# A three-layer tower on one core: maxima of the scores, token operands and prologue rearranged, and products that nobody reads added

## The diff under test

- FFN: the maxima taken during an FFN go from 16 to 20, three scores in each of the first four steps, and VectorE's `hidden_low(k)` stands before the maxima of its step. `hidT`'s high part has three buffers instead of two. Four further maxima (20 to 23) are taken before the loop of the attention.
- Token operands: the qg, ev and mix products of the next sequence but one stand at the end of the FFN instead of at the start of the attention; ScalarE's copies and VectorE's mix split move with them.
- Prologue: GpSimd's small fills stand before the splits of the weights; `q_stack` and `k_stack` are filled by ScalarE; VectorE's `selections()` stands behind the first mix split, the one-hots of sequence 1 before the qk splits; the mix products stand among the ev products.
- `keep_busy(n, count)` multiplies a constant into bank n, which nobody reads: 22 before the first `turn_tok`, 12 before the first scores, and 14 in the last sequence before its wait for `h_normed`.

```diff
+FFN_MAX = MG + 4
-ONE_BANK = 10
-EARLY = MG + 2
+ONE_BANK = 12
-RING = 2
+RING_H, RING_L = 3, 2
...
 # gpsimd
+            pool.memset(v_ext[:, :, :, HD:VW], 0.0).then_inc(v_set, 1)
+            pool.wait_ge(v_set, 1)
+            pool.memset(v_ext[:, :, :, HD:HD + 1], 1.0).then_inc(v_set, 1)
+
+            for c in range(2):
+                pool.memset(f32(sel1[c][:, :]), 0.0).then_inc(sel_zeroed, 1)
+                pool.memset(f32(sel2[c][:, :]), 0.0).then_inc(sel_zeroed, 1)
+                pool.memset(f32(w2[c][:, :, D:WX]), 0.0).then_inc(ffn_set, 1)
             for n, (dst, at, width, load) in enumerate(SPLITS):
...
-            pool.memset(f32(q_stack[0:MAXROW, :, :]), 0.0).then_inc(stacks_set, 1)
-            pool.memset(f32(k_stack[0:STK, :, :]), 1.0).then_inc(stacks_set, 1)
...
-            first("v_made", NT)
+            seq_waits(pool, 0, 1)("hot_made", NT)
...
 # scalar: fills of q_stack at the start, of k_stack after the first token operands
+            act.activation(q_stack[0:MAXROW, :, :].rearrange("p s n -> p (s n)"),
+                           iota_free[0:MAXROW, 0:1].broadcast_to([MAXROW, SLOTS * GH * T]), ACT.Copy)\
+                .then_inc(stacks_set, 1)
...
 # vector, prologue
-            for n in range(len(SPLITS)):
+            for n in range(3):
                 weight_low(n)
...
             for j in range(ND):
                 mix_low(first, j)
+            weight_low(3)
+            selections()
...
+            dve.wait_ge(idx_in, 32)
+            for j in range(ND):
+                one_hotT(j)
+            for i in range(NT):
+                one_hot(i, 1)
             dve.wait_ge(small_loaded, 16 * 6)
...
 # vector, FFN
-                if more:
-                    max_of(wait_next, 0)
-                hidden_low(0)
-                for k in range(1, NH):
+                for k in range(NH):
+                    hidden_low(k)
                     if more:
-                        for n in (2 * k - 1, 2 * k):
+                        for n in (range(3 * k, 3 * k + 3) if k < 4 else range(4 + 2 * k, 6 + 2 * k) if k < NH - 1 else ()):
                             max_of(wait_next, n)
-                    hidden_low(k)
...
 # tensor
+            def keep_busy(n, count):
+
+                for _ in range(count):
+                    pe.matmul(bank[n], toep[0][:, 0:P], toep[0][:, :], start=True, stop=True)
+
+            keep_busy(2, 22)
             pe.wait_ge(split_l, ND + 3)
             turn_tok(first)
...
+            second("hotT_made", ND)
+            for j in range(ND):
+                tok_queries(second, j)
+            first("qk_l", 1)
+            for i in range(NT):
+                ev_product(second, i)
+            first("v_made", NT)
             first("qk_l", 2)
-            for n in (2, 3):
-                qk_product(n)
-            first("v_made", NT)
+            keep_busy(7, 12)
             for n in range(MG):
                 scores_for_max(0, 0, n, True)
+                if n in (2, 6):
+                    second("ev_made", 3 + n // 6)
+                if n in (2, 4, 6, 8):
+                    qk_half(2 + (n - 2) // 4, (n - 2) // 2 % 2)
+                if n in (10, 12):
+                    mix_product(second, (n - 10) // 2, MIX_FIRST)
...
+                else:
+                    keep_busy(3, 14)
+
                 wait("h_normed", 1)
...
-                for k in range(NH):
-                    if k:
-                        next_scores(2 * k)
+                for k in range(NH - AHEAD):
+                    next_scores(3 * k)
                     wait("hid_h", k + 1)
                     wait("hid_l", k + 1)
                     for i in range(NT):
-                        if i == 2 and NH - AHEAD <= k < NH - 1:
-                            next_scores(2 * k + 1)
+                        if i == NT - 1:
+                            next_scores(3 * k + 1)
+                        last = down(k, i)
+                    last.then_inc(S["hid_used"], 1)
+                    up(k + AHEAD, 0, 3)
+                    next_scores(3 * k + 2)
+                    up(k + AHEAD, 3, 6)
+                    up_low(k + AHEAD)
+                for k in range(NH - AHEAD, NH):
+                    n = ONE_BANK + 2 * (k - NH + AHEAD)
+                    next_scores(n)
+                    wait("hid_h", k + 1)
+                    wait("hid_l", k + 1)
+                    for i in range(NT):
+                        if i == 2:
+                            next_scores(n + 1)
                         last = down(k, i)
...
 # tensor, end of the FFN
                 if more:
+                    tok_queries(wait_later, 1)
+                    scores_for_max(b, 1, FFN_MAX + 2)
+                    for i in range(NT):
+                        if i >= ND:
+                            wait_next("qk_l", i + 1)
+                        ev_product(wait_later, i)
+                        if i == 1:
+                            scores_for_max(b, 1, LEAD - 1)
+                    for j in range(ND):
+                        wait_later("ev_made", ND + j + 1)
+                        mix_product(wait_later, j)
```

More of the change, by code:

```diff
@@ L139, in tower_kernel @@
         even2 = cut(ev_pool, 1536, D)
-        hidT = [cut(hot, 0, RING, T), cut(hot, 1024, RING, T)]
+        hidT = [cut(hot, 0, RING_H, T), cut(hot, RING_H * T, RING_L, T)]
         rows = [hidT[c][:, 0, 0:D] for c in range(2)]
@@ L175, in max_bank @@
         def max_bank(n, first=False):
-            if n < MG:
-                return 4 + n % 3 if first else 5 if n < ONE_BANK else 4 + n % 2
+            if n < MG and first:
+                return 4 + n % 3
+            if n < FFN_MAX:
+                return 5 if n < ONE_BANK else 4 + n % 2
             return 5 + n % 2 if n < LEAD else 3 + n % 3
@@ L350, in _ @@
                 pool.memset(f32(w2[c][:, :, D:WX]), 0.0).then_inc(ffn_set, 1)
-            pool.memset(f32(q_stack[0:MAXROW, :, :]), 0.0).then_inc(stacks_set, 1)
-            pool.memset(f32(k_stack[0:STK, :, :]), 1.0).then_inc(stacks_set, 1)
+            for n, (dst, at, width, load) in enumerate(SPLITS):
+                pool.wait_ge(w_loaded[load], 32)
+                pool.tensor_scalar(flat(dst[0]), wstage[:, at:at + width], 1.0, 0.0, ALU.mult, ALU.add)\
+                    .then_inc(split_h, 1)
             pool.wait_ge(small_loaded, 16 * 6)
@@ L407, in _, with tok_queries @@
                 act.activation(g_mat[0][:, j, :], bank[j][:, 0:D], ACT.Copy).then_inc(g_split_h, 1)
-            def tok_operands(wait):
+            def tok_queries(wait):
                 for j in range(ND):
@@ L414, in tok_operands, with tok_values @@
                         act.activation(qgT[part][:, j, :], bank[QG[2 * j + part]], ACT.Copy).then_inc(S["qg_made"], 1)
+            def tok_values(wait):
                 for i in range(NT):
@@ L447, in _ @@
             first = seq_waits(act, 0)
-            tok_operands(first)
+            tok_queries(first)
             for j in range(ND):
                 mix_high(first, j)
+            tok_values(first)
+            act.activation(k_stack[0:STK, :, :].rearrange("p s n -> p (s n)"),
+                           minus_half[0:STK, 0:1].broadcast_to([STK, SLOTS * GH * T]), ACT.Copy, scale=-2.0)\
+                .then_inc(stacks_set, 1)
             act.wait_ge(ffn_loaded, 16 * 4)
@@ L513, in hidden_high @@
                 def hidden_high(k):
-                    if k >= RING:
-                        wait("hid_used", k - RING + 1)
+                    if k >= RING_H:
+                        wait("hid_used", k - RING_H + 1)
                     act.wait_ge(S["gelu_made"], b * NH + k + 1)
-                    act.activation(hidT[0][:, k % RING, :], gelu[:, k % GELUS, :], ACT.Copy).then_inc(S["hid_h"], 1)
+                    act.activation(hidT[0][:, k % RING_H, :], gelu[:, k % GELUS, :], ACT.Copy).then_inc(S["hid_h"], 1)
                 for k in range(NH):
@@ L569, in _, with selections, mix_low @@
                     .then_inc(split_l, 1)
-            for n in range(len(SPLITS)):
+            for n in range(3):
                 weight_low(n)
[L572 to L582, removed]
+            def selections():
+                dve.wait_ge(sel_zeroed, 4)
+                for g in (0, 32):
+                    dve.tensor_copy(sel1[0][:, g:g + 4], ident[:, 1:9:2]).then_inc(sel_made, 1)
+                    dve.tensor_copy(sel2[0][:, SHIFTS + g:SHIFTS + g + 4], ident[:, 9:17:2]).then_inc(sel_made, 1)
+                dve.tensor_copy(sel1[1][:, 64:68], ident[:, 1:9:2]).then_inc(sel_made, 1)
+                dve.tensor_copy(sel2[1][:, SHIFTS + 64:SHIFTS + 68], ident[:, 9:17:2]).then_inc(sel_made, 1)
+                dve.reduce_max(token_of[:, :], ident[0:LR, 0:LR].rearrange("p (g i) -> p i g", i=4), axis=AX.X)\
+                    .then_inc(sel_made, 1)
+            def mix_low(wait, j, banks=MIX):
                 wait("mix_h", j + 1)
```

(103 more changed lines are left out.)

42 lines of the change are left out of this document (18 added, 24 removed).

## The computation

```python
# B, T, V = 4, 512, 256; idx is (4, 512), 16 heads of 16, FFN width 1024
e = one_hot(idx, V)
K = (tril_toeplitz(v) @ e) @ Wk.T                  # token layer: linear attention, causal, no softmax
Q = e @ Wq.T
h = where(causal, Q @ K^T, 0) @ (e @ Wv.T) + 0.001
q, k, v = split(layernorm(h) @ qkv_w.T + qkv_b)    # attention over all 512 tokens
h = h + softmax(q @ k^T / sqrt(16)) @ v @ out_w.T + out_b
x = layernorm(h)                                   # m1, m2: outer products of tokens 1..16 of x
u = gelu(x @ W1.T + scale * (x @ m1^T) + b1)
h = h + u @ W2.T + scale * (u @ m2^T) + b2
```

## Where the time went without the edit

| | before |
|---|---|
| median of 3 runs | 576.81 us (576.48 to 582.93) |
| profiled execution: own time / span of its trace | 581.52 us / 579.2 us |
| mean granted clock of TensorE, share of full speed | 0.934 |
| busy: TensorE / VectorE / ScalarE / GpSimd | 487.5 / 354.0 / 258.3 / 71.5 us |

### Profiler output for the unedited kernel

The page is one execution under the profiler, slowest core; times in us unless marked ns, Lnnn a source line. Parts: engine busy times, 40 slices in busy tenths (PEclk is TensorE's granted clock), DMA queues, the critical chain, the costliest instruction groups (busy, mean ns, idle before and its releaser), DMA issues.

```text
span 579.2 us, 7998 instructions
## 1 busy us (share of the span) xinstructions
PE 487.5 (84%) x2588; PEld 332.2 (57%) x2588; DVE 354.0 (61%) x708; ACT 258.3 (45%) x473; POOL 71.5 (12%) x86
## 2 busy tenths in 40 slices
PE   3677589999987689999986689999986669997795
PEld 2466264566765564465765564465765545544584
DVE  3975957774753488865743488865743477742523
ACT  1601046666432247666441247666441225685251
POOL 3813500000010040000100040000100040000200
PEclk9888577999999999999999799999999887999798
DMA  8205330300260014300450014300350022300001
GB/s 239 115 1 68 41 55 3 57 3 1 55 74 1 0 49 66 35 1 7 65 56 0 0 46 67 35 1 4 66 57 0 0 63 39 49 2 1 1 1 36
DMA packets 14835, 21.11 MB, mean 36 GB/s; under 512 B 3168, under 2 KB 7136, under 8 KB 14816
## 3 DMA queue, kind: packets, MB, share of 16 engines
q1 hardware_dynamic: 14816, 20.87, 20.7%
HBM read 5.92 MB, written 2.10 MB: 14 GB/s over the span
## 4 chain that ended last, share of the span: by engine, by line
issue 42%; PE 33%; DVE 11%; POOL 5%; DMA 3%; ACT 2%; SPq 2%; DVEq 1%; POOLq 0%
PE bank L1223 10%; PE bank L1214 8%; PE bank L980 4%; PE bank L1034 3%; DVE hot L812 3%; PE bank L1047 2%; DVE sel_h L574 2%; POOL rstd L358 2%; POOL w_l L369 2%; PE bank L961 2%; DMA probs<-in_woT_dram 1%; POOL h L378 1%; PE bank L943 1%; PE bank L865 1%; PE bank L1198 1%
## 5 line engine op out<-in xcount | busy, mean ns | idle before, releaser
L660 DVE TENSOR_REDUCE row_max<-bank 128x1 f32<-128x512 f32 x256 | 165.0, 684 | 107.0 <-PE bank L980 106.5
L480 ACT ACTIVATE probs<-bank 128x512 f32<-128x512 f32 x256 | 137.7, 600 | 81.6 <-PE bank L1034 80.8
L980 PE MATMUL bank<-k_stack,q_stack 80*128 80x512 f32 x256 | 112.2, 454 | 16.1 <-DVE row_max L660 6.8
L1034 PE MATMUL bank<-q_stack,k_stack 98*128 98x512 f32 x256 | 102.5, 440 | 0.8 <-DMA q_stack<-neg_max_l 0.7
L1223 PE MATMUL bank<-w_h,hot 128*128 128x272 f32 x256 | 59.0, 305 | 31.0 <-DVE hot L812 30.9
L1034 PEld LDWEIGHTS bank<-q_stack,k_stack 98*128 98x128 f32 x256 | 47.6, 197 | 60.6 <-ACT probs L480 34.0
L980 PEld LDWEIGHTS bank<-k_stack,q_stack 80*128 80x128 f32 x256 | 52.6, 208 | 38.7 <-DVE row_max L660 18.7
L1047 PE MATMUL bank<-probs,v_ext 128*32 128x512 f32 x512 | 69.9, 619 | 0.7 <-ACT probs L480 0.7
L1223 PEld LDWEIGHTS bank<-w_h,hot 128*128 128x128 f32 x256 | 44.6, 197 | 40.1 <-issue 38.1
L517 ACT ACTIVATE hot<-probs 128x512 fp32r<-128x512 f32 x32 | 20.2, 632 | 72.6 <-PE bank L1223 72.4
L358 POOL TENSOR_TENSOR rstd<-var_eps,minus_half 128x2 f32<-128x2 f32 (+1 forms) x12 | 9.8, 819 | 285.8 <-DVE var_eps L611 285.8
(11 more groups left out here) (173 smaller groups left out, 798.5 us busy)
## 6 DMA issues: line engine op xcount, KB each, us to landing
k_stack<-qk_h SPq DMA_DIRECT2D x32, 128.0 KB, 4.2
q_stack<-qk_h SPq DMA_DIRECT2D x32, 128.0 KB, 5.1
k_stack<-qk_l SPq DMA_DIRECT2D x16, 128.0 KB, 3.8
q_stack<-qk_l SPq DMA_DIRECT2D x16, 128.0 KB, 5.4
out_dram<-h SPq DMA_DIRECT2D x16, 128.0 KB, 1.7
probs<-in_idx_dram SPq DMA_DIRECT2D x5, 256.0 KB, 3.2
probs<-in_wqkvT_dram SPq DMA_DIRECT2D x1, 768.0 KB, 6.6
probs<-in_w2T_dram SPq DMA_DIRECT2D x1, 768.0 KB, 8.5
```

What stands on the lines that cost most here:

```text
L480: act.activation(probs_ring[:, s % PROBS, i, :], bank[scoresT_bank(n)], ACT.Exp, scale=float(HD) ** -0.5).then_inc(S["exped"], 1)
L660: dve.reduce_max(row_max[:, g % 2, at:at + 1], bank[max_bank(n, first)], axis=AX.X)\
L980: pe.matmul(bank[max_bank(n, first)], q_stack[0:80, g % SLOTS, at + P * i:at + P * (i + 1)], k_stack[0:80, g % SLOTS, at:at + T], start=Tr ...
L1034: pe.matmul(bank[scoresT_bank(n)], k_stack[0:STK, g % SLOTS, T * i + P * kb:T * i + P * (kb + 1)], q_stack[0:STK, g % SLOTS, T * i:T * (i ...
```

## Timing with the edit

New time over old: 0.9169, so faster.

| | before | after |
|---|---|---|
| median | 579.04 us (576.48 to 582.93, 4 runs) | 531.26 us (530.49 to 531.96, 4 runs) |
| ratio, 95% interval | | 0.9169 (0.9105 to 0.9234) |
| profiled execution: own time / span | 581.52 / 579.2 us | 530.49 / 528.8 us |
| mean granted clock | 0.934 | 0.980 |

A forecast was written before the change was run, and what follows sets the result against it. The prediction took TensorE's idle time and clock to set the time almost everywhere. Its terms, 21 + 3 + 7 + 4 + 3 + 3.5 - 1 = 40.5 us, gave 536.3 us; it predicted 537 us, range 525 to 554.

The forecast's parts named there:

- FFN, forecast 21 us: Down products of three FFNs: splitting hidT first leaves 0.4 to 0.5 us of each wait, 7 us per FFN, 21 in all.
- 2 us had been counted apart: Clock: fewer holes in the FFNs were to give another 2 us.
- The 0.89 that the forecast gave for the third FFN: Granted clock at which the prediction said the third FFN ran before the change.
- Seams between FFN and attention, forecast 3 us: Operands and scores moved into 1.9 us of idle TensorE at each seam: 1 us each, 3 in all.
- Prologue, forecast 7 + 4 + 3 us less 1 us: Prologue: fills and selection copies moved 7, one-hots moved 4, second sequence's token products moved 3, unread products 1 back.
- the fills and the order of the products, against 7: Prologue: fills to ScalarE and ahead of the loads, selection copies behind the mix operand, counted as 7 us.
- the one-hots and what now fills those waits, against 4: Prologue: one-hots that hold the first maxima 4.8 us move into idle time, 4 us.
- the token products, against 3: Prologue: token products of the second sequence move into the waits of the stacks and maxima, 3 us.
- the 10.0 us: Prologue: VectorE stands 10.0 us at the selection copies, behind GpSimd's fills, ahead of the mix operand.
- the sum's last term: Prologue: the 22 unread products may outlast their wait at half clock, 1 us back.
- Unread products in the last sequence, forecast 1.5 us: Last wait of 4.3 us for xn: 14 idle products fit there and should give 1.5 us by the clock.
- The way to the other side: Denser TensorE granted 0.89 throughout instead of 0.934, longer seam waits: 570 us, not faster; within 2% 0.06, slower 0.02.

## Looking back

### Why the prediction was right

The main cause of the measured 47.8 us is the place of one VectorE operation, the split of the FFN's hidden operand, in its queue. TensorE issues the score of a next maximum last before its wait for the operand; VectorE had to take that maximum (0.69 us) before the split (0.69 us), though neither needs the other. With nothing but the split put ahead of the maxima the old kernel took 543.99 instead of 580.07 us; with the split put back behind a maximum the changed kernel took 562.88 instead of 531.26 us. The second cause is the prologue: with the old fills and selection copies put back the changed kernel took 543.01 us.

Point by point, with the stages of the profiled executions:

- FFN, forecast 21 us from waits that go from 1.47 us to 0.4 or 0.5 us. The waits went to 0.3 to 0.5 us, as said, and the down products of the three FFNs take 23.8 us less (106.6 to 82.8 us). The first FFN, at full clock before and after, gave 6.7 us against 7 forecast. The second and third gave 9.1 and 8.0 us. Their clock rose from 0.91 and 0.95 to 1.00; for that 2 us had been counted apart, and it is 3.7 us over the first FFN's size. (The 0.89 that the forecast gave for the third FFN is of a stretch with the seam in it.)
- Why the remaining waits did not vanish: the split still stands behind the maximum of the step's last score. Put one maximum earlier, the kernel took 521.01 us and the down products 23.6 us per FFN instead of 27.6 us. So the change took about two thirds of what this order offers (23.8 of 23.8 + 3 x 4.0 us), and neither the banks nor VectorE's total work forbade more.
- This was overlooked in the change: its third score, issued in the middle of the up products, brought a smaller wait back. With two scores a step and only the order changed, the old kernel's down products took 22.7 us per FFN, without a wait. The four more scores cost 0.9 us of that (23.6 - 22.7 us), the wait that came with them 4.0 us.
- Seams between FFN and attention, forecast 3 us. They give 5.7 us, and the attentions behind them take 1.4 us more: in the second one TensorE's waits for transfers into the stack of the queries went from 0.4 to 2.2 us. Net 4.3 us.
- Prologue, forecast 7 + 4 + 3 us less 1 us, measured 17.9 us. Four marks tell the terms apart. The first attention product of the token layer starts at 18.81 instead of 27.85 us: 9.0 us for the fills and the order of the products, against 7. The first score starts at 48.31 instead of 58.53 us: another 1.2 us, where 1 us of loss had been forecast for the unread products. The first group's maxima are turned at 59.41 instead of 74.60 us: another 5.0 us for the one-hots and what now fills those waits, against 4. And the first transposed score starts at 68.41 instead of 86.33 us: another 2.7 us for the token products, against 3.
- A part of the 9.0 us is chance. In four kernels with the same code up to that first mark it lay at 18.81, 19.82, 20.15 and 20.91 us, and in two with the old code at 27.85 and 27.36 us. By these the step is worth 6.5 to 9.0 us.
- A step was missing there. ScalarE's copies of the mix operand ended at 23.0 us before and end at 16.6 us now, because the mix products were also put ahead of the ev products. The forecast did not have this, and without it only a part of the 10.0 us could have been won: 26.6 - 23.0 = 3.6 us by these rows, an estimate.
- The standstill itself was not a wait for the fills of the selection tiles, which ended at 16.07 us, before VectorE's copies began at 16.50 us. The copies of 128x4 elements lasted until 26.58 us, as long as GpSimd filled the stacks of queries and keys (to 26.54 us); in the changed kernel such a copy takes 0.16 us. So moving the stacks' fills off GpSimd may have been enough without the new order of the copies; no run parts the two.
- The step that failed there is the sum's last term, "may outlast their wait at half clock: 1 back". The 22 unread products did outlast their wait, by 1.0 us (13.63 instead of 12.67 us between the first attention product and the first transpose of the token layer). But they ran at full clock, and with the 12 further ones the clock stayed at 1.00 in the stretch behind, where it is 0.72 without them. That stretch takes 15.87 instead of 17.15 us, so that they gave back 1.3 us where the forecast had a loss alone.
- The one-hots have no run of their own. The two transposed and four plain ones took 10.25 us before, from 53.35 us on, beside GpSimd's split of w_l, and take 2.0 us now, ahead of it.
- Unread products in the last sequence, forecast 1.5 us. In the profiled executions the last attention took 72.7 us with them and 73.7 us without, but 74.2 us in two other changed kernels that have them, since the clock fell there all the same. All 48 together bring 1.7 us by the medians. That they help at all in the last sequence is not shown.
- The last attention takes 4.0 us less, most of which was not foreseen: without the unread products it still takes 3.0 us less. Before, TensorE entered it at a clock of 0.50 after a seam in which it was busy 9.56 of 13.90 us; now the seam holds token products of a sequence that does not exist, it is busy 12.01 of 12.63 us, and the clock stays at 1.00. The old kernel with only the split moved still had 0.59 in its first 12 us there and 76.4 us for the stage; the changed one without the unread products had 1.00 there. That the token products cause it is read from those traces; no run took them away alone.
- The way to the other side, a denser TensorE that is granted a lower clock, did not occur: the mean granted clock rose from 0.934 to 0.980.

The forecast gain of 40.5 us is below the measured 47.8 us because nearly every term came out larger, above all the clock of the second and third FFN, the last attention and the prologue's first step, the latter partly by chance. Only the unread products of the last sequence gave less than forecast.

What the Trainium skill says bears on two of these. Its page "Perfetto Trace Analysis", section "Optimization Strategy", says that a gap repeating on the engine that should be saturated can mean too few buffers for the next tile. Here a gap of 1.47 us repeated 21 times, and the run with only the order changed removed it with one score bank and two buffers as before; the third buffer was not needed for it. Its page "Trainium Architecture — The Big Picture", section "What this means for kernel authors", says that VectorE and GpSimd share a port pair under an exclusive lock. The one-hots at 10.25 us beside GpSimd's work and 2.0 us without it agree with that, and so do the selection copies, 10.08 us beside GpSimd's fills and 0.16 us without them.

### What to carry to other kernels

Where a saturated engine has the same gap at every step, look at what stands directly ahead of the awaited operation in its own engine's queue, and whether that was itself started last; moving the awaited operation ahead of unrelated work costs nothing and may be worth more than added buffers. Count such a gap by the period of the step and not by its listed wait, and add the clock that it costs afterwards. Before discounting a standstill of an engine, look up when the operands behind it were ready, and whether the change moves that moment too. A gain of a microsecond read from one profiled execution can be chance: look at the same stage in other kernels that have the same code there.

### What the runs showed of the hardware that was not expected

- The waits of 1.47 us were enough to lose clock in some FFNs and not in others: the same FFN step ran at a granted clock of 1.00, 0.91 and 0.95 in the first, second and third FFN of the kernel before, and at 1.00 in all of them once the waits were gone. With the waits put back into the changed kernel the clock was 1.00, 0.91 and 1.00 and the down products took 34.6, 37.7 and 34.6 us.
- A wait of 1.47 us cost 1.70 us of the step's period at full clock: the listed wait begins at the modelled end of the last product, 0.39 us after its start, while in a stream the next product starts 0.23 us after it; and the first down product behind the wait is followed after 0.20 instead of 0.13 us.
- Products of 80x512 and 98x512 at a granted clock of 0.50 start 0.43 us apart; at 1.00 a product of 80x512 is followed after 0.23 us. In the changed kernel TensorE was busy for 9.90 of 12.10 us at a clock of 1.00 before 60.4 us, then for 4.81 of 8.00 us at 0.51 up to the first transposed score, and then without a gap for 7.60 us at 0.50.
- The same wait does not always cost the clock: with the same 14 unread products ahead of it and 1.39 to 1.44 us of wait left, the last attention took 72.7 us in two of the changed kernels (as changed, and with the old fills) and 74.2 us in two others (split put back, split one maximum earlier).
- In the kernel before, seven small VectorE operations that started from 16.50 us on all ended at about 26.6 us, together with GpSimd's two large fills of other tiles. The first of the seven, and the two fills, by timeline:

```profile
16.50 10.08 DVE L574 CAST sel_h<-one_r 128x4 fp32r<-128x4 f32 x1
...
16.15 5.23 POOL L351 MEMSET q_stack<- 96x6144 f32 x1
21.32 5.22 POOL L352 MEMSET k_stack<- 98x6144 f32 x1
```
